# Sums over later history and the products dt u moved ahead of a selective-scan loop, in reused and in-place buffers

## The diff under test

The sums over later history of all eight tiles are made ahead of the loop, into a buffer for eight tiles that lies where the gated outputs `yg` are written later, tile by tile. dt u of history is made for all eight tiles ahead of the loop and written over dt of history; it now waits for the tile's sums, which read that dt. dt u of the own tokens is written over u of history, for four tiles ahead of the loop and for the other four in the first slots of it. The three waits on buffers for two tiles go away. What TensorE reads and the number of operations stay the same.

```diff
--- before.py
+++ after.py
@@ -146,7 +146,8 @@
     EARLY_EXP = CATCH_UP + 5
     POOLED_AT = {s: s + 6 for s in range(NG4 + 3, UNITS_H - 6, 2)}
     POOLED = tuple(POOLED_AT.values())
-    LEAD_TURN, LEAD_TAIL, LEAD_GAIN, LEAD_OWN = 7, 9, 8, 6
+    LEAD_TURN, LEAD_GATE = 7, 8
+    OWN_AHEAD = 4
 
 
     SPLIT = (slice(0, HIST + 1), slice(HIST + 1, L))
@@ -212,11 +213,13 @@
         a_diag = at("a_diag", [P, DT, NS, BLK])
         e_hist = [at(f"e_hist{i}", [P, NBLK, NS, BLK]) for i in range(RE - 1)]
         d_diag = at("d_diag", [P, DT, P])
-        tail_dt, carry_t, carry = at("tail_dt", [P, 2, HIST]), at("carry_t", [P, P]), at("carry", [P, 2, NS])
+        carry_t, carry = at("carry_t", [P, P]), at("carry", [P, 2, NS])
         at = Region(nc, scan_at + 72 * KB, 52 * KB)
         gain, b_pad = at("gain", [P, RG, 4, OWN]), at("b_pad", [P, HB, NS, BLK])
+        tails_at = at.at
         yg = at("yg", [P, DT, OWN])
-        dtu_h, dtu_o = at("dtu_h", [P, 2, HIST]), at("dtu_o", [P, 2, OWN])
+        tail_dt = Region(nc, tails_at, 8 * KB)("tail_dt", [P, DT, HIST])
+        at.at += 4 * KB
         prod = at("prod", [P, RP, 4, OWN])
         late_dt = at("late_dt", [P, DT - 2, L])
 
@@ -368,21 +371,24 @@
 
             return {0: state[0], 2: state[1], 4: state[1]}.get(h, args_p)
 
+        def dtu_h(d):
+
+            return dt[d][:, 0:HIST]
+
+        def dtu_o(d):
+
+            return u[:, d, 0:HIST]
+
         def history_gain(engine, d):
 
-            engine.wait_ge(soft_done, d + WHOLE if d else FIRST)
-            if d >= 2:
-                engine.wait_ge(tdtu_made, d - 1)
-            engine.tensor_tensor(dtu_h[:, d % 2, :], dt[d][:, 0:HIST], u[:, d, 0:HIST],
-                                 ALU.mult).then_inc(dtuh_done, 1)
+            engine.wait_ge(tail_done, d + 1)
+            engine.tensor_tensor(dtu_h(d), dt[d][:, 0:HIST], u[:, d, 0:HIST], ALU.mult).then_inc(dtuh_done, 1)
 
         def own_gain(engine, d):
 
             engine.wait_ge(soft_done, d + WHOLE)
-            if d >= 2:
-                engine.wait_ge(drive_done, NG4 * (d - 1))
-            engine.tensor_tensor(dtu_o[:, d % 2, :], dt[d][:, HIST:], u[:, d, HIST:],
-                                 ALU.mult).then_inc(dtuo_done, 1)
+            engine.wait_ge(dtuh_done, d + 1)
+            engine.tensor_tensor(dtu_o(d), dt[d][:, HIST:], u[:, d, HIST:], ALU.mult).then_inc(dtuo_done, 1)
 
         def at_slot(s, lead, step=NG4):
 
@@ -686,7 +692,7 @@
                     if d >= 2:
                         pe.wait_ge(carry_done, d - 1)
                     for t in range(HB):
-                        last = pe.transpose(tp_dtu[:, P * t:P * (t + 1)], dtu_h[:, d % 2, P * t:P * (t + 1)],
+                        last = pe.transpose(tp_dtu[:, P * t:P * (t + 1)], dtu_h(d)[:, P * t:P * (t + 1)],
                                             ident[:, :])
                     last.then_inc(tdtu_made, 1)
 
@@ -709,7 +715,7 @@
                         pe.wait_ge(weighted_done, {3: 2, 4: 3, 5: 4}.get(h, by_vector(h)))
                     for i in range(2):
                         r = slice(BLK * (2 * half + i), BLK * (2 * half + i + 1))
-                        last = pe.matmul(args_of(h)[:, 512 * i:512 * (i + 1)], tail_dt[r, d % 2, P * tb:P * (tb + 1)],
+                        last = pe.matmul(args_of(h)[:, 512 * i:512 * (i + 1)], tail_dt[r, d, P * tb:P * (tb + 1)],
                                          a_diag[r, d].rearrange("p n x -> p (n x)"), start=True, stop=True)
                     last.then_inc(args_done, 1)
 
@@ -816,7 +822,7 @@
                     for d in at_slot(s, LEAD_TURN):
                         if d >= 3:
                             turn_gain(d)
-                    for d in at_slot(s, LEAD_GAIN):
+                    for d in at_slot(s, LEAD_GATE):
                         if d in GATE_TILES[1:]:
                             gate(d + 1)
                     if s == NG4 - 2:
@@ -1251,10 +1257,10 @@
 
                 def tail_sums(d):
 
+                    if d == 0:
+                        dve.wait_ge(bc_done, 1)
                     dve.wait_ge(soft_done, d + WHOLE if d else FIRST)
-                    if d >= 2:
-                        dve.wait_ge(args_done, 2 * HB * (d - 1))
-                    dve.tensor_tensor_scan(tail_dt[:, d % 2, ::-1], one[:, 0:1].broadcast_to([P, HIST]),
+                    dve.tensor_tensor_scan(tail_dt[:, d, ::-1], one[:, 0:1].broadcast_to([P, HIST]),
                                            dt[d][:, HIST:0:-1], 0.0, ALU.mult, ALU.add).then_inc(tail_done, 1)
 
                 def weighted(h):
@@ -1301,11 +1307,10 @@
 
                 tail_sums(0)
                 turned_b()
-                tail_sums(1)
-                for h in range(4):
+                for d in range(1, DT):
+                    tail_sums(d)
+                for h in range(5):
                     weighted(h)
-                tail_sums(2)
-                weighted(4)
                 for s in range(GROUPS):
                     catching_up = s == CATCH_UP
                     if s % NG4 == 1 and s >= NG4:
@@ -1314,8 +1319,6 @@
                     mine = UNITS_AT.get(s, ())
                     if catching_up:
                         weighted(EARLY_EXP)
-                    for d in at_slot(s, LEAD_TAIL):
-                        tail_sums(d)
                     if not catching_up:
                         for h in mine[:1]:
                             if h not in POOLED:
@@ -1468,7 +1471,7 @@
                     pool.wait_ge(dtuo_done, d + 1)
                     if s >= RG:
                         pool.wait_ge(h_done, s - RG + 1)
-                    pool.tensor_tensor(gain[:, s % RG], dtu_o[:, d % 2:d % 2 + 1, :].broadcast_to([P, 4, OWN]),
+                    pool.tensor_tensor(gain[:, s % RG], dtu_o(d).unsqueeze(1).broadcast_to([P, 4, OWN]),
                                        bb[:, 4 * g4:4 * g4 + 4, :], ALU.mult).then_inc(drive_done, 1)
 
                 def weighted_by_pool(h):
@@ -1489,7 +1492,10 @@
                 LONG_SUMS = [[NG4 * (d - 2) + n for d in range(3, DT)] for n in (0, 1)]
                 history_gain(pool, 0)
                 own_gain(pool, 0)
-                history_gain(pool, 1)
+                for d in range(1, DT):
+                    history_gain(pool, d)
+                for d in range(1, OWN_AHEAD):
+                    own_gain(pool, d)
                 for s in range(-2, GROUPS):
                     late_carry = s > 0 and s % NG4 == NG4 - 1
                     if 0 <= s + 1 < GROUPS and not late_carry and s not in LONG_SUMS[1]:
@@ -1502,11 +1508,8 @@
                         enter(s + 1)
                     if s in POOLED_AT:
                         weighted_by_pool(POOLED_AT[s])
-                    for d in at_slot(s, LEAD_GAIN):
-                        if d >= 2:
-                            history_gain(pool, d)
-                    for d in at_slot(s, LEAD_OWN):
-                        own_gain(pool, d)
+                    if -1 <= s < DT - OWN_AHEAD - 1:
+                        own_gain(pool, s + 1 + OWN_AHEAD)
                     if s in PAIRED:
                         pool.wait_ge(prod_done, s + 1)
                         low = prod[:, s % RP, 0:2, :]
```

## The program it belongs to

```python
dt = jax.nn.softplus(ts @ W_dt.T + b_dt)          # (b, 512, 1024)
A = -jnp.exp(A_log)                               # (1024, 16)

def step(state, inp):
    dt_t, B_t, C_t, u_t = inp
    dA = jnp.exp(dt_t[..., None] * A)
    state = state * dA + (dt_t * u_t)[..., None] * B_t[:, None, :]
    y = jnp.einsum('bdn,bn->bd', state, C_t)
    return (state, y)
...
y = ys.transpose(1, 0, 2) + x * D
y = y * jax.nn.silu(gate)
return y @ W_out.T
```

## Where the time went without the edit

| | |
|---|---|
| time, median of 3 | 298.34 us (298.09 to 298.67) |
| profiled execution: time, span of the slowest core | 297.16 us, 295.0 us |
| spans of the 8 cores | 292.7 to 295.0 us |
| busy share of the span: TensorE, VectorE, ScalarE, GpSimd | 90%, 83%, 61%, 70% |
| chain that ended last, by engine | PE 62%, DVE 15%, ACT 12%, issue 6%, DMA 2%, POOL 1% |

### Its profile

One profiled execution on the slowest core, in us unless ns is written; L12 is line 12 of the kernel. 1 busy time (PEld: TensorE's weight loads), 2 busy tenths in 40 slices (PEclk: granted clock), 3 DMA queues, 4 the chain that ended last, 5 costly groups with the idle time before them and its releaser, 6 DMA issues.

```text
span 295.0 us, 4761 instructions; the slowest of 8 cores (292.7 to 295.0 us)
## 1 busy us (share of the span) xinstructions
PE 264.6 (90%) x1630; PEld 185.4 (63%) x1630; DVE 245.9 (83%) x288; ACT 180.2 (61%) x374; POOL 206.0 (70%) x184
## 2 busy tenths in 40 slices
PE   6778998998687889999999699879999889999994
PEld 2366785445454466666766367556555679999992
DVE  3599878347897879999999999989988899998822
ACT  4484857976788277667868668749515344544421
POOL 2394956424955635999999898995615499999740
PEclk9999999869799799999999779999999999999998
DMA  6974321299900000000000000021126427434001
GB/s 88 295 188 126 87 86 42 61 197 291 365 7 0 0 2 0 3 0 1 2 0 2 0 1 3 2 80 63 32 55 174 137 79 215 126 103 120 30 0 71
DMA packets 12579, 23.12 MB, mean 78 GB/s; under 512 B 2666, under 2 KB 4122, under 8 KB 12428
## 3 DMA queue, kind: packets, MB, share of 16 engines
q1 hardware_dynamic: 12556, 22.83, 27.6%
HBM read 21.86 MB, written 0.96 MB: 77 GB/s over the span
## 4 chain that ended last, share of the span: by engine, by line
PE 62%; DVE 15%; ACT 12%; issue 6%; DMA 2%; POOL 1%; SPq 1%; DVEq 0%; ACTq 0%
PE bank L749 15%; PE bank L712 10%; PE bank L51 7%; PE bank L52 6%; PE bank L53 6%; PE bank L759 4%; PE bank L631 4%; ACT bank L1032 3%; DVE bank L1279 3%; PE bank L726 3%; DMA x_raw<-x 2%; PE bank L781 2%; PE bank L746 2%; DVE e_hist L1267 1%; DVE wx_lo L1197 1%
## 5 line engine op out<-in xcount | busy, mean ns | idle before, releaser
L1471 POOL TENSOR_TENSOR gain<-dtu_o,bb 128x1024 f32<-128x1024 f32 x32 | 75.5, 2359 | 15.7 <-DVE bank L1279 8.8
L1279 DVE TENSOR_TENSOR_SCAN bank<-bank,gain 128x1024 f32<-128x1024 f32 x32 | 73.2, 2288 | 2.7 <-ACT bank L1032 1.6
L749 PE MATMUL bank<-prod,ident 128*128 128x256 f32 x244 | 63.4, 404 | 0.0
L749 PEld LDWEIGHTS bank<-prod,ident 128*128 128x128 f32 x244 | 46.8, 198 | 20.4 <-issue 9.7
L712 PE MATMUL bank<-a_diag,tail_dt 32*128 32x512 f32 x128 | 38.3, 706 | 8.5 <-DVE e_hist L1267 5.9
L1289 DVE TENSOR_TENSOR prod<-bank,cc 128x1024 f32<-128x1024 f32 x32 | 38.9, 1214 | 1.2
L1032 ACT ACTIVATE bank<-late_dt,a_neg 128x255 f32<-128x255 f32 x96 | 39.7, 462 | 0.0
L1267 DVE TENSOR_TENSOR e_hist<-bank,dtu_t 128x1024 f32<-128x1024 f32 x22 | 26.5, 1214 | 13.4 <-ACT bank L1019 13.4
L1019 ACT ACTIVATE bank<-bank 128x1024 f32<-128x1024 f32 x22 | 22.0, 1008 | 21.6 <-PE bank L712 21.4
L1479 POOL TENSOR_TENSOR e_hist<-e_hist,dtu_t 128x1024 f32<-128x1024 f32 x10 | 23.5, 2354 | 5.9 <-ACT e_hist L1019 5.6
L1526 POOL TENSOR_TENSOR wg_lo<-q,wg_hi 128x512 fp32r<-128x512 f32 (+1 forms) x14 | 17.3, 1250 | 10.9 <-ACT wg_hi L1125 10.7
(11 more groups left out here) (188 smaller groups left out, 571.2 us busy)
## 6 DMA issues: line engine op xcount, KB each, us to landing
wraw<-w_in SPq DMA_DIRECT2D x16, 256.0 KB, 3.8
q<-qw_gu SPq DMA_DIRECT2D x12, 256.0 KB, 4.1
bb<-bc_scratch SPq DMA_DIRECT2D x4, 512.0 KB, 9.1
cc<-bc_scratch SPq DMA_DIRECT2D x4, 512.0 KB, 13.5
wo<-w_out SPq DMA_DIRECT2D x1, 2048.0 KB, 19.5
q_late<-qw_gu SPq DMA_DIRECT2D x8, 256.0 KB, 3.2
q_late<-qw_d SPq DMA_DIRECT2D x6, 256.0 KB, 3.6
x_raw<-x SPq DMA_DIRECT2D x4, 256.0 KB, 6.8
```

Of the source, the lines that this page charges most:

```text
L749: last = pe.matmul(yp, ident[:, :], prod[:, s % RP, n, :], start=False, stop=(g4 == NG4 - 1 and n == count - 1))
L1279: dve.tensor_tensor_scan(state[s % 2], state[s % 2], gain[:, s % RG].rearrange("p n t -> p (n t)"), 0.0, ALU.mult, ALU.add).then_inc(h_don ...
L1471: pool.tensor_tensor(gain[:, s % RG], dtu_o[:, d % 2:d % 2 + 1, :].broadcast_to([P, 4, OWN]), bb[:, 4 * g4:4 * g4 + 4, :], ALU.mult).then_ ...
```

## Expected

The prediction took TensorE and VectorE together to bound the loop. It credited 1.3 us between 107 and 157 us and 0.9 us near 163, nothing for GpSimd or ahead of the loop: 2.2 us, so 296.2 us, range 294.3 to 298.4.

## Timing with the edit

Slower: a run takes 1.4% more time than it did.

The changed kernel takes 302.44 us (median; 299.87 to 303.59) against 298.21 us (297.74 to 298.67): the ratio is 1.0135, with a 95% interval of 1.0087 to 1.0182. It is slower. The profiled execution took 301.46 us; the cores' spans lie between 293.7 and 299.7 us, where they lay between 292.7 and 295.0 us before. The mean granted clock of TensorE is 0.956 over the cores, before 0.973.

A forecast was written before the change was run, and what follows sets the result against it.

The forecast's parts named there:

- the 2.2 us credited inside the loop: Gain from VectorE's sums leaving the loop: 1.3 us between 107 and 157 us, 0.9 us near 163.
- TensorE and VectorE are both full in the loop: Loop, 107 to 157 us: TensorE busy 49.77 of 50 us, VectorE 48.91, GpSimd 44.58; the first two bound it.
- VectorE's share: Sums leaving the loop, part on the path: about 2.6 us between 107 and 157, at most 2.3 us near 163.
- the 0.84 us of the text: Sums in the loop: time the others were said to take, against 2.30 us for the sum of 163.28.
- VectorE's sums follow the softplus and fill idle time: Ahead of the loop: the moved sums fit into VectorE's idle time; the loop starts when it did.
- GpSimd's first gain: Ahead of the loop: even starting 1 to 2 us later, it ends before the carry at 71.14.
- The stretching: Rival, ahead of the loop: VectorE and GpSimd lengthen each other's short operations; about 300 us; slower overall had 0.11.
- A late start is paid once: Loop start: 1.5 to 2 us later, with no gain inside the loop, was put at about 300 us.

## Afterwards

### Why the prediction was wrong

The prediction was 296.2 us, a gain of 2.2 us; the kernel took 302.44 us, 1.35% more than before. The main cause: made ahead of the loop, the sums over later history on VectorE and the products dt u on GpSimd run beside each other and wait for each other, so that six of the eight sums took 1.14 us each instead of 0.66 to 0.69 us. The last sum therefore ended after the first exponential was there, VectorE's first weighted product (an exponential times dt u of history, which TensorE needs before the first carry can enter the loop) came 2.05 us after the first exponential started instead of 1.05 us, the loop started 1.0 us later, and TensorE spent 26 us of a core's span at 1.2 GHz instead of 16 us (twice the part of the mean granted clock that is missing to 1, times the span, as a mean over cores and executions: 0.956 of 296.7 us, 0.973 of 293.6 us). With GpSimd's products held back by one changed wait until the sums were done, and everything else as in the change, the kernel took 298.71 us, 1.0003 times the time before. With the first weighted product of the kernel before made late and nothing moved, it took 302.69 us at the same low mean clock (0.957). So two steps failed: the start of the loop was not kept, which brought the loss, and the 2.2 us credited inside the loop did not come even where the start was kept, which is why curing the loss gave 298.71 us and not 296.2.

Point by point:

- *TensorE and VectorE are both full in the loop, and GpSimd is not the limit.* Right for the stretch it was read from and for GpSimd: with its products alone moved ahead the time stayed (ratio 1.0015). For the loop as a whole VectorE was not the limit either: with the sums alone moved ahead, scan 0 to scan 31 took 140.0 us, as before.
- *VectorE's share gives 1.3 us between 107 and 157 us and 0.9 us near 163.* Half right. The five sums took 0.67, 0.67, 1.05, 0.84 and 2.30 us, so that only one of the others took the 0.84 us of the text; the 2.6 us and 2.3 us that the forecast worked with are right. From scan 7 to scan 20, which holds the four sums that were credited, the loop was 1.5 us faster as a mean over the cores (54.6 against 56.1 us). But the step from scan 20 to 21 was 0.86 us slower (6.31 against 5.45 us), and 0.92 us slower with TensorE at the upper clock there (5.86 against 4.94 us, both kernels with matmuls added in its gaps): near 163 us scan 20 had to wait for ScalarE, which had two table loads around a silu ahead of its decays, and VectorE came earlier only to wait. The row of the changed kernel on core 7:

```profile
168.50 2.30 DVE L1285 TENSOR_TENSOR_SCAN bank<-bank,gain 128x1024 f32<-128x1024 f32 x1 [1.77 <-ACT bank L1038]
```

  The sum that took 2.30 us before had stood mostly in time in which that scan could not start anyway: without it the step from scan 19 to 20 took 5.4 instead of 5.5 us on core 1. Why the next step, from scan 20 to 21, became longer was not isolated; it did so too with the sums alone moved (7.08 us) and with the products alone moved (6.79 us). From scan 7 to 21 the real gain was about 0.6 us (60.9 against 61.5 us), not 2.2, and over the whole loop none: 140.0 us with GpSimd's products held back until the sums were done, 140.0 us before.
- *VectorE's sums follow the softplus and fill idle time, so the loop starts when it did.* This is the step that failed and brought the loss. It took VectorE's sums to be as long ahead of the loop as alone and looked for the danger on GpSimd. Alone they do fit: with only the sums ahead, six took 4.05 us and VectorE waited 1.68 us for the exponential; the time was 0.9995 of before. Together with the products six took 6.48 us, and the loop started at 71.4 us instead of 70.4. The change itself pairs them: dt u is written over dt, so the product of a tile must wait for its sum, and runs just beside the next tile's sum.
- *GpSimd's first gain (the inputs of the first group) may start 1 to 2 us later and still ends before the carry.* Right: it started at 66.37 instead of 64.24 us on the slowest core and ended at 68.7, the carry came at 72.46.
- *The stretching was named, but as a thing that delays the first gain, at 300 us.* The engine was the wrong one. It was VectorE's first weighted product that was late. Two rows of the kernel before had shown the size, a sum that took 2.30 us where one alone takes 0.66, and the gain on GpSimd beside it:

```profile
162.70 2.33 POOL L1471 TENSOR_TENSOR gain<-dtu_o,bb 128x1024 f32<-128x1024 f32 x1
163.28 2.30 DVE L1257 TENSOR_TENSOR_SCAN tail_dt<-one,late_dt 128x256 f32<-128x256 f32 x1
```

  They were read as time to be won in the loop and not as the price of putting the sums and the products of all tiles side by side.
- *The clock had no term.* TensorE's clock was low in some stretches before as well (16 us of a core's span), and the sum assumed that this would stay. After the change it was 26 us. Over the compared executions, three cores of the changed kernel that kept a mean clock of 0.977 had spans of 291.7 to 292.8 us, no longer than before; seven at 0.940 to 0.945 had 299.3 to 301.8 us. With matmuls that compute nothing put into TensorE's gaps inside the loop, the changed kernel's mean clock rose from 0.956 to 0.980 and its mean span fell from 296.7 to 294.4 us; with the same matmuls the kernel before fell from 293.6 to 293.3 us, so that about 2 of the 3.1 us between the two were the clock's.
- *A late start is paid once.* It is paid more than once. With only the first weighted product of the kernel before delayed, by 1.9 us as a mean, the loop started 2.55 us later, the mean clock fell from 0.973 to 0.957, the mean span grew by 4.9 us and the time by 1.62%.

The stretching agrees with what the Trainium skill says in "SBUF — State Buffer", section "Who interferes with whom": a VectorE instruction with two inputs in SBUF contends with a GpSimd instruction that reads SBUF, while one with at most one such input, outside certain modes, does not. The traces here agree: the sum reads two inputs from SBUF and took 1.14 us instead of the 0.66 to 0.69 us that it takes alone, while the loop's scan, which reads one input from PSUM, kept 2288 and 2289 ns beside GpSimd's gains in both kernels.

On the clock, the Trainium skill's "TensorE: Matmul & The Clock Gate", section "Loop structure matters more than you think", says that the loop nest determines whether matmuls run at the upper clock: they do where they follow each other, and not where the engine waits between them. The matmuls added into the waits agree: at unchanged useful work the clock of the stretch from 92 to 112 us (core 3) went from 0.74 to 1.00.

What stays open: why the clock comes back after one short stretch in one kernel and stays low for three times as long in the other, with the same gaps of 0.76 and 1.65 us ahead of the fall, was only seen (core 1, 96 to 108 us) and not taken apart; so the step from a late start to a low clock is shown by the delayed kernel as a whole, not gap by gap. And both halves alone have a mean clock a little lower than before (0.966 and 0.964 against 0.973), and with the products held back it is 0.962; which gap in the loop does that was not isolated.

### What to carry to other kernels

Idle time of an engine is only free if the engine it shares a resource with is idle too: before filling a gap, look for a row in which the same operation ran beside the other engine, and price it by that row. A dependency made by writing in place decides who runs beside whom; here one wait, all sums first and then all products, was worth 1.3%. Where TensorE already falls to its lower clock at times, as here, a delay at the start of a loop can cost a multiple of itself, and the clock needs a term of its own in the forecast. And an engine that is nearly full in one stretch is not thereby the limit of the whole loop: here VectorE gave up 5.5 us of work and the loop took the same 140.0 us.

### What the runs showed of the hardware

- A scan of 128x256 in f32 with both inputs in SBUF takes 0.66 to 0.69 us alone, 1.14 us in a row beside GpSimd products of the same size that read SBUF, and up to 2.30 us if it meets a GpSimd product of 128x1024 (2.33 us). The products are longer as well, from 0.73 to 1.11 us each.
- The two did not slow each other bit by bit but took turns. In the changed kernel all 56 sums (8 cores) that started while a GpSimd product was under way ended 0.54 to 0.55 us after that product's end, and each product that started during a sum ended 0.52 us after the sum's end. The sum of 2.30 us above fits: the gain ended at 165.03, the sum at 165.58. So what such a scan loses is about what is left of the GpSimd operation when it starts.
- Which one waits depends on who starts first: in the kernel before, the sum of tile 0 started 0.05 us ahead of its product and took 0.69 us, and the product took 1.17.
- Side by side, six of each took 7.7 us from the first start to the last end; one after the other, 9.0 us (one further product stands in both). So the overlap is worth something to the pair, and costs the one that is waited for.
- A scan of 128x128, half the size, took 0.42 us alone and 2.50 us beside a gain of 2.34 us, and ended 0.27 us after it.
- Sixteen matmuls that compute nothing, put into TensorE's gaps, made the kernel before 0.42% faster (0.9929 to 0.9987), with a mean granted clock of 0.982 instead of 0.973. The mean span fell by 0.3 us only; the spread of the cores' spans fell as well (standard deviation 1.2 instead of 1.7 us), and the time is that of the slowest core.
